# Two heads of an attention pair as two row tiles of TensorE, with stacked queries and keys of 64 rows a head

### What does this kernel compute?

```python
qn = layer_norm(Q); q, k, v = heads(qn @ Wq + bq), heads(KV @ Wk + bk), heads(KV @ Wv + bv)
attn = softmax(einsum('bhqd,bhkd->bhqk', q, k) / sqrt(16))
x = Q + (einsum('bhqk,bhkd->bhqd', attn, v) merged @ Wo + bo)
x = x + silu(layer_norm(x) @ W1 + b1) @ W2 + b2
# then linear attention over the same keys
Q_phi, K_phi = elu(x), elu(KV)
x = x + (Q_phi @ (K_phi^T @ KV)) / (Q_phi . sum(K_phi) + 1e-6)
return layer_norm(x) * gamma + beta
```

### Which lines change?

Each head of a pair gets 64 rows of its own in both stacks: 48 for the three parts, and in the queries two more for the maximum (high and low), against ones in the keys. A score matmul covers one head, over 48 rows (50 in the transposed scores) that begin at row 0 or 64, and two such matmuls follow each other with different rows and different banks of PSUM. The scores are thus 32 matmuls of 120 columns a batch instead of 16 of 240; the transposed scores stay 16 of 256 columns. The key stack is doubled, so its copies no longer wait for the transposed scores of the batch before and stand ahead of the maximum's copies on the queue. Query copies are six of half the size instead of three. Exponentials take two banks (120x1024) at a time, four a batch instead of eight, and the transposed scores are made in four groups of four matmuls.

```diff
-    PAIRS = H // 2
+    PAIRS, GROUPS = H // 2, H // 4
+    HEAD = 64
...
             def period(sp, g, f, a, b, d, e):
                 def copy_queries():
                     if b is not None:
-                        sp.wait_ge(st_ps, done(b, PAIRS))
+                        sp.wait_ge(st_ps, done(b, GROUPS))
                         settled(sp)
                     sp.wait_ge(q_split, done(f))
                     for part, src in enumerate((q_hi, q_hi, q_lo)):
-                        sp.dma_start(q_stack[32 * part:32 * part + 32, f.slot].bitcast(F32), src[:].bitcast(F32)
-                                     ).then_inc(q_stacked, 16)
+                        for ab in range(2):
+                            r = HEAD * ab + DH * part
+                            sp.dma_start(q_stack[r:r + DH, f.slot].bitcast(F32), src[64 * ab:64 * ab + 64].bitcast(F32)
+                                         ).then_inc(q_stacked, 16)
 
                 def copy_keys():
                     if is_first(f):
-                        sp.wait_ge(k_fixed, 9)
-                    if a is not None:
-                        sp.wait_ge(st_ps, done(a, PAIRS))
+                        sp.wait_ge(k_fixed, 2)
+                    if b is not None:
+                        sp.wait_ge(st_ps, done(b, GROUPS))
                         settled(sp)
                     sp.wait_ge(k_split, done(f))
                     settled(sp)
                     for part, src in enumerate((k_hi, k_lo, k_hi)):
                         for ab in range(2):
-                            r = 32 * part + DH * ab
-                            sp.dma_start(k_stack[r:r + DH, ab].bitcast(F32), src[64 * ab:64 * ab + 64].bitcast(F32)
+                            r = HEAD * ab + DH * part
+                            sp.dma_start(k_stack[r:r + DH, f.slot].bitcast(F32), src[64 * ab:64 * ab + 64].bitcast(F32)
                                          ).then_inc(k_stacked, 16)
 
...
+                if f is not None and not is_first(f):
+                    copy_keys()
                 if a is not None:
 
                     for ready, part, src in ((maxT_hid, 0, maxT_hi), (maxT_split, 1, maxT_lo)):
                         sp.wait_ge(ready, done(a))
-                        sp.dma_start(q_stack[96 + 2 * part:98 + 2 * part, a.slot].bitcast(F32),
-                                     src[:].bitcast(F32)).then_inc(max_stacked, 16)
+                        r = PARTS * DH + part
+                        sp.dma_start(q_stack[r:r + HEAD + 1:HEAD, a.slot].bitcast(F32), src[:].bitcast(F32)
+                                     ).then_inc(max_stacked, 16)
                 if new:
                     load_x(g)
                 if f is not None:
                     if not is_first(f):
                         copy_queries()
-                    copy_keys()
+                    else:
+                        copy_keys()
...
-        K_DMAS, Q_DMAS = PARTS * 2, PARTS
+        K_DMAS, Q_DMAS, MAX_DMAS = PARTS * 2, PARTS * 2, 2
...
-            def scores(a, b, e, t, half):
-                if t == 0 and half == 0:
+            def scores(a, b, e, t):
+                if t == 0:
                     pe.wait_ge(k_stacked, 16 * K_DMAS * done(a))
                     pe.wait_ge(q_stacked, 16 * Q_DMAS * done(a))
                     if b is not None:
                         pe.wait_ge(cn_set, done(b))
-                if t == 0 and half == 1 and e is not None:
-                    pe.wait_ge(x3_set, done(e))
-                if t > 0:
-                    pe.wait_ge(max_set, done(a, 2 * QT, 2 * (t - 1) + half + 1))
-                for p in range(half * PAIRS // 2, (half + 1) * PAIRS // 2):
-                    last = nc.tensor.matmul(S[:, p // 2, (p % 2) * LQ:(p % 2) * LQ + 2 * LK],
-                                            q_stack[0:96, a.slot, p, t * P:(t + 1) * P],
-                                            k_stack[0:96, :, p], start=True, stop=True)
-                last.then_inc(s_ps, 1)
+                for half in range(2):
+                    if t == 0 and half == 1 and e is not None:
+                        pe.wait_ge(x3_set, done(e))
+                    if t > 0:
+                        pe.wait_ge(max_set, done(a, 2 * QT, 2 * (t - 1) + half + 1))
+                    for m in range(4):
+                        for ab in range(2):
+                            rows = slice(HEAD * ab, HEAD * ab + PARTS * DH)
+                            last = nc.tensor.matmul(S[:, 2 * half + ab, m * LK:(m + 1) * LK],
+                                                    q_stack[rows, a.slot, 4 * half + m, t * P:(t + 1) * P],
+                                                    k_stack[rows, a.slot, 4 * half + m], start=True, stop=True)
+                    last.then_inc(s_ps, 1)
 
...
-            def scores_T(a, b, p):
-                if p == 0:
-                    pe.wait_ge(max_stacked, 16 * 2 * done(a))
+            def scores_T(a, b, i):
+                if i == 0:
+                    pe.wait_ge(max_stacked, 16 * MAX_DMAS * done(a))
+                if i == 1:
                     pe.wait_ge(maxT_split, done(a))
                     if b is not None:
                         pe.wait_ge(hT_split, done(b))
-                if p >= 4:
-                    pe.wait_ge(probs_set, done(a, PAIRS, p - 3))
-                for ab in range(2):
-                    last = nc.tensor.matmul(S[0:LK, p % 4, ab * LQ:(ab + 1) * LQ], k_stack[0:100, ab, p],
-                                            q_stack[0:100, a.slot, p], start=True, stop=True)
+                if i >= 2:
+                    pe.wait_ge(probs_set, done(a, GROUPS, i - 1))
+                for m in range(2):
+                    for ab in range(2):
+                        rows = slice(HEAD * ab, HEAD * ab + PARTS * DH + 2)
+                        last = nc.tensor.matmul(S[0:LK, 2 * ((i + 1) % 2) + ab, m * LQ:(m + 1) * LQ],
+                                                k_stack[rows, a.slot, 2 * i + m], q_stack[rows, a.slot, 2 * i + m],
+                                                start=True, stop=True)
                 last.then_inc(st_ps, 1)
 
             def attend(a, b, f, G):
-                pe.wait_ge(probs_set, done(a, PAIRS, 2 * G + 2))
+                pe.wait_ge(probs_set, done(a, GROUPS, G + 1))
...
-                                            v_aug[:, a.slot, h], probs[:, h], start=True, stop=True)
+                                            v_aug[:, a.slot, h], probs[:, 4 * G + 2 * (c % 2) + c // 2], start=True, stop=True)
...
-                    for p in range(4):
-                        scores_T(a, b, p)
+                    scores_T(a, b, 0)
+                    scores_T(a, b, 1)
                 down(2)
                 if a is not None:
-                    scores_T(a, b, 4)
-                    scores_T(a, b, 5)
+                    scores_T(a, b, 2)
                 down(3)
                 if a is not None:
-                    scores_T(a, b, 6)
-                    scores_T(a, b, 7)
+                    scores_T(a, b, 3)
...
-                    for p in range(PAIRS):
-                        act.wait_ge(st_ps, done(a, PAIRS, p + 1))
-                        nc.scalar.activation(probs[:, 2 * p:2 * p + 2], S[0:LK, p % 4].rearrange("k (h q) -> k h q", h=2),
+                    for i in range(GROUPS):
+                        act.wait_ge(st_ps, done(a, GROUPS, i + 1))
+                        bank = 2 * ((i + 1) % 2)
+                        nc.scalar.activation(probs[:, 4 * i:4 * i + 4],
+                                             S[0:LK, bank:bank + 2].rearrange("k b (m q) -> k (b m) q", m=2),
...
-                V.tensor_reduce(neg_max[:, t].rearrange("p (a m) -> p m a", a=2)[:, pairs],
-                                S[:].rearrange("p b n -> p (b n)").rearrange("p (m n) -> p m n", n=LQ)[:, pairs, 0:2 * LK]
-                                .rearrange("p m (a k) -> p m a k", a=2),
+                V.tensor_reduce(neg_max[:, t].rearrange("p (a m) -> p a m", a=2)[:, :, pairs],
+                                S[:, 2 * half:2 * half + 2, 0:4 * LK].rearrange("p a (m k) -> p a m k", k=LK),
...
-                G.memset(k_stack[:].bitcast(F32), 0.0).then_inc(k_fixed, 1)
-                for n, rows_ in enumerate((4, 3, 2, 1)):
-                    pool.wait_ge(k_fixed, 1 + 2 * n)
-                    for ab in range(2):
-                        G.memset(k_stack[96:96 + rows_, ab].bitcast(F32), float((n + ab) % 2)).then_inc(k_fixed, 1)
-                pool.wait_ge(k_fixed, 9)
+                pool.wait_ge(shift1, 1)
+                for ab in range(2):
+                    r = HEAD * ab + 2 * DH
+                    if ab:
+                        pool.wait_ge(k_fixed, 1)
+                    G.memset(k_stack[r:r + DH + 2].bitcast(F32), 1.0).then_inc(k_fixed, 1)
+                pool.wait_ge(k_fixed, 2)
 
```

(18 more changed lines are left out.)

### What does the profiler show before the change?

How to read it: one execution, slowest core, us unless ns; L and a number is a source line. 1 busy time by engine, 2 the same in 40 slices (tenths; PEclk the granted TensorE clock), 3 DMA queues, 4 the chain that set the end, 5 groups by cost and what they waited for, 6 DMA issues and landing times.

```text
span 926.0 us, 21786 instructions
## 1 busy us (share of the span) xinstructions
PE 892.5 (96%) x7640; PEld 818.4 (88%) x7640; DVE 671.4 (73%) x1543; ACT 578.1 (62%) x1259; POOL 560.6 (61%) x911
## 2 busy tenths in 40 slices
PE   6879999999999999999999999999999999999996
PEld 3558999999999999999999999999999999998885
DVE  4666777777777777777777777777777777777755
ACT  3546667666666766666676666666666666666542
POOL 5234356765665676565567656566765656676556
PEclk9789999999999999999999999999999999999998
DMA  7333344442344444234444423444442244443000
GB/s 212 62 61 58 57 81 80 76 63 59 59 68 81 81 76 64 59 57 69 80 81 76 66 59 56 69 80 82 75 67 60 55 69 80 81 76 52 15 13 34
DMA packets 56675, 63.69 MB, mean 69 GB/s; under 512 B 8051, under 2 KB 44021, under 8 KB 56566
## 3 DMA queue, kind: packets, MB, share of 16 engines
q1 hardware_dynamic: 56134, 61.51, 37.8%
q10 hardware_dynamic: 432, 0.79, 0.6%
HBM read 15.87 MB, written 8.39 MB: 26 GB/s over the span
## 4 chain that ended last, share of the span: by engine, by line
PE 91%; DVE 4%; DMA 2%; ACT 1%; issue 1%; SPq 1%; POOL 1%; POOLq 0%; DVEq 0%; ACTq 0%
PE X L536 19%; PE X L442 18%; PE X L328 17%; PE S L552 6%; PE S L458 6%; PE X L568 6%; PE X L366 5%; PE S L328 5%; PE S L404 3%; PE S L366 2%; PE X L382 1%; DMA k_stack<-k_hi 1%; PE S L491 1%; PE X L478 1%; DVE neg_max L944 1%
## 5 line engine op out<-in xcount | busy, mean ns | idle before, releaser
L1247 POOL TENSOR_TENSOR a_lo<-act_f,a_hi 128x512 fp32r<-128x512 f32 x128 | 163.8, 1292 | 177.5 <-ACT a_hi L699 177.5
L835 ACT ACTIVATE probs_all<-S 120x512 f32<-120x512 f32 x256 | 135.2, 602 | 30.6 <-PE S L552 30.6
L442 PE MATMUL X<-hT_lo,w_hi 128*128 128x256 f32 x512 | 148.2, 290 | 0.0
L705 ACT ACTIVATE late<-X 128x512 f32<-128x512 f32 x128 | 75.8, 592 | 112.7 <-PE X L442 112.7
L536 PE MATMUL X<-w_lo,a_hi 128*128 128x256 f32 x512 | 145.3, 284 | 0.0
L442 PE MATMUL X<-hT_hi,w_lo 128*128 128x256 f32 x512 | 143.0, 279 | 0.0
L442 PE MATMUL X<-hT_hi,w_hi 128*128 128x256 f32 x512 | 142.8, 279 | 0.0
L536 PE MATMUL X<-w_hi,a_hi 128*128 128x256 f32 x512 | 142.4, 278 | 0.0
L536 PE MATMUL X<-w_hi,a_lo 128*128 128x256 f32 x512 | 142.4, 278 | 0.0
L944 DVE TENSOR_REDUCE neg_max<-S 128x8 f32<-128x960 f32 x128 | 141.0, 1144 | 0.2 <-PE S L458 0.2
L952 DVE SCALAR_TENSOR_TENSOR act_f<-late,X 128x512 f32<-128x512 f32 x128 | 86.9, 679 | 36.4 <-ACT late L705 36.2
(11 more groups left out here) (169 smaller groups left out, 2415.1 us busy)
## 6 DMA issues: line engine op xcount, KB each, us to landing
q_stack<-q_hi SPq DMA_DIRECT2D x62, 256.0 KB, 5.6
xs<-in_x_dram SPq DMA_DIRECT2D x32, 256.0 KB, 2.7
q_stack<-q_lo SPq DMA_DIRECT2D x31, 256.0 KB, 7.0
out_dram<-x_tiles SPq DMA_DIRECT2D x31, 256.0 KB, 2.1
k_stack<-k_hi SPq DMA_DIRECT2D x128, 60.0 KB, 4.2
cs<-in_ctx_dram SPq DMA_DIRECT2D x32, 120.0 KB, 2.1
k_stack<-k_lo SPq DMA_DIRECT2D x64, 60.0 KB, 4.0
act_f<-in_L_xattn_W_dram SPq DMA_DIRECT2D x1, 1024.0 KB, 7.7
```

Of the source, the lines that this page charges most:

```text
L442: last = nc.tensor.matmul(o, (w1_hi, w1_lo)[s][:, c, m * P:(m + 1) * P], (hT_hi, hT_lo)[v][:, c], start=(n == 0), stop=(n == len(parts) - 1))
L705: nc.scalar.activation(th[:, u % 2], X[:, 2 + u % 2], ACT.Tanh, scale=0.5).then_inc(th_set, 1)
L835: nc.scalar.activation(probs[:, 2 * p:2 * p + 2], S[0:LK, p % 4].rearrange("k (h q) -> k h q", h=2), ACT.Exp).then_inc(probs_set, 1)
L1247: G.tensor_tensor(a_lo[:, u], act_f[:, u], a_hi[:, u].bitcast(F32), ALU.subtract).then_inc(a_split, 1)
```

### How long did it take before?

| | |
|---|---|
| time, median of 3 runs | 928.46 us (927.31 to 928.86) |
| profiled execution, its own time | 927.86 us |
| its span | 926.0 us |
| TensorE matmuls busy | 892.5 us, 96% |
| VectorE busy | 671.4 us, 73% |
| ScalarE busy | 578.1 us, 62% |
| GpSimd busy | 560.6 us, 61% |
| mean granted clock of TensorE | 0.984 of full speed |

### What happened to the run time?

The kernel now needs 3.0% more time.

The kernel got slower: 955.47 us (954.38 to 956.61) against 928.19 us; the ratio is 1.0299, interval [1.0286, 1.0312].

What follows compares the result with a forecast made beforehand. The prediction took TensorE, busy 96% of the span, to set the pace. Gains of 0.1 and 0.7 us less 0.25 us for tile changes gave 0.55 us times 32 batches, about 17 us: 911 us, range 892 to 938.

Steps and rivals of the forecast that it cites:

- the change of tiles: TensorE switching between full array and row tiles: 0.05 us for each of five stretches, 0.25 us a batch.
- 0.8 us of gains: Per batch on TensorE: 0.1 us from the first scores and 0.7 us from three of four groups of transposed scores.
- The first scores: TensorE's first score matmuls: as side-by-side row tiles they could take half as long, but only 0.1 us a batch counted.
- The wide exponentials: ScalarE's exponentials over two banks: they cost the same as before, so nothing was counted for them.
- the keys' copies: Copies into the key stack: they leave the path; no separate gain was counted.
- the last group of transposed scores: Fourth group, ahead of the turn of the period: not counted, as other engines were expected to hold that turn.
- The worry that VectorE's maxima would swallow the gain on the first scores: VectorE's maximum and later low part would hold things up, so only 0.1 us a batch was counted there.
- The strongest way to the other side: Row tiles don't overlap, each half-width matmul holds TensorE 111 ns: 57 us more, about 985 us; slower overall had 0.23.

### Why was the prediction wrong?

The change was forecast to save 17 us, and it cost 27. The kernel is bound by TensorE, which is busy 96% of the span before and after; that was right, and so the time follows mainly what TensorE is held with.

**The main cause: going from the full array to row tiles and back costs 0.3 to 0.4 us, five times a batch, and the tiles save less than that.** By the trace it is 1.7 us a batch, and the tiles save about 1.0. With the row tiles taken back (and the keys' double stack with them), and the rest of the change kept, the kernel took 935.3 us instead of 955.5: they are 20 of the 27 us. A period in the middle of the run fell by 0.66 us, from 27.84 to 27.18, which is about the difference of the two. With one more stretch of tiles in each batch, made by cutting an existing one in two without more work, it took 964.8 us: 9.3 us for 32 further changes there and back, 0.29 us each, or 0.35 by the periods in the middle of the run. The same cut in the kernel before, without tiles, took 928.3 us, so the cut itself is free. In the trace the load of the weights for the first tiled matmul starts 0.20 us after the start of the last full-array matmul, instead of with it; it then no longer runs ahead of its own matmul, on the way in and on the way out. That a change of the tiling mode drains the engine is stated in the Trainium skill, "TensorEngine Tiling (Array Packing)", section Key Properties. The trace agrees in so far as nothing new starts for these 0.20 us; whether the array is empty by then it doesn't show.

**The step that failed.** The prediction gave the change of tiles 0.05 us for each of five stretches, 0.25 us a batch. By the held time of the stretches it was 0.28 to 0.40 us each, 1.7 us a batch. The estimate had been read off one edge, the one from transposed scores to the attend matmuls, whose column tiles were already there before (0.09 us too long), and then halved. The other edge of that same place, from the attend back to the full array, was not looked at, and the edges in front of it did not exist yet. With five times 0.33 us in place of 0.25 us the same sum, which expected 0.8 us of gains, would have been a loss of about 0.85 us a batch. It is by chance that this is close to the 0.86 us that a period got longer (26.98 to 27.84): the tiles made 0.66 of it, and the rest came from the wide exponentials, which the sum had put at nothing.

**The first scores did not get shorter at all.** The prediction had 32 matmuls of 120 columns as two tiles side by side take half as long as 16 of 240, and only doubted that the gain would reach the end. The tiles do run side by side: two matmuls start 3 ns apart. But a pair starts every 112 ns, and one full-array matmul of 240 columns held TensorE for 111 to 112 ns. With 60 columns instead of 120 a pair still starts every 112 ns, so the streamed columns are not what sets it. The kernel before already had a sign of this. These are full-array transposes of 128 columns in its timeline:

```profile
476.53 1.04 PE L404 MATMUL S<-ident,aug 128*128 128x128 f32 x8
```

They start every 0.109 us, and eight of them take 1.04 us, where eight scores of 240 columns take 1.06. What stays the same between these are the weights of 128 columns that each matmul brings. The Trainium skill, "TensorE: Matmul & The Clock Gate", section LDWEIGHTS, puts a load at its columns over 1.2 in nanoseconds, whatever the rows: as an estimate 107 ns for 128 columns. The 112 ns of the pairs agree with that if both tiles load at the same time, which no run here shows. That loads set the distance is inferred, as no run changed the weights' width. A cost of some 55 ns for every tiled matmul, whatever its weights, would do as well: the attend matmuls, with weights of only 32 columns, come in fours every 0.216 us, 54 ns each. The halving came only where the stream is long: the transposed scores, of 256 columns, pass as a pair every 0.116 us, which is half of what they took. Even there a stretch of four went from 0.48 to 0.62 us, because the edges cost more than the two steps saved.

**The wide exponentials were not neutral.** The prediction said they cost the same. Their busy time did: 127.6 us in 128 of them, against 135.2 us in 256. But before, the first of the last two exponentials could start after two matmuls, and the one in their place now waits for four, and ScalarE, VectorE and then TensorE's first transposes of the next period stand behind it. With the tiles taken back, the wide exponentials kept the kernel at 935.3 us; with the narrow ones as well it took 927.8 us. That is 7.5 of the 27 us, and a share of 5.6 us is seen as 0.18 us a batch at the turn of the period.

**Right, but of no weight:** the keys' copies gave nothing back. Before, TensorE had waited for them only twice in the run, 2.5 us in all; their new place was not tried by itself, but the held time of the tiles leaves nothing for it. The six query copies of half the size don't count either (they were in the run of 927.8 us), and the last group of transposed scores gained next to nothing (0.56 to 0.52 us). The worry that VectorE's maxima would swallow the gain on the first scores did not come to bear, since there was no gain; with half the columns, and VectorE reading half as much, a period fell by only 0.07 us. The strongest way to the other side was named wrongly: tiles that don't overlap, 985 us. They overlap (a pair every 112 ns, not every 222), and the time was lost at the edges.

### What carries over to other kernels?

Before a stretch of matmuls is put into row tiles, count how often TensorE goes in and out of them in a period: here each way there and back costs 0.3 to 0.4 us, as much as the tiles save on about three pairs of 256 columns (0.117 us a pair). Look also for a distance that fewer streamed columns don't shorten: here, with 128 columns of weights, a pair starts every 112 ns with 120 and with 60 columns, so splitting a 240-column matmul into two tiles of 120 was worth nothing. An instruction that does the work of two waits for the inputs of both; at the head of a chain that turns the period it costs, even if its busy time is less.

### What did the runs show of the hardware?

- Row tiles run side by side: matmuls of two tiles start 3 ns apart, and two matmuls of 256 columns pass in 0.116 us, which is what one takes on the full array. If the program gives four of one tile and then four of the other, the records still show ten of sixteen in pairs, 11 to 15 ns apart.
- Matmuls of 48 rows, in pairs, with 128 columns of weights, have the same distance of 112 ns with 120 and with 60 streamed columns. On the full array, matmuls of 128 columns start every 109 ns and matmuls of 240 columns every 111 to 112 ns.
- At a change between full array and row tiles the next weight load starts 0.20 us after the start of the last matmul; there and back costs 0.29 us a time by the whole kernel's time, 0.35 us by its period in the middle of the run, and 0.28 to 0.40 us by the held time of single stretches.
